# A two-layer graph kernel on eight cores: idle matmuls ahead of the first transposes, two groups rectified by ScalarE, x loaded first, new orders

## What was changed

24 idle matmuls (idle tile by idle tile, 254 columns, into a part of PSUM that nothing reads) run on TensorE before it waits for the identity matrix. Groups 2 and 4 of x are rectified by ScalarE (`rectify_x`, with `shift_x` on VectorE) and not by `norm_x` on VectorE. x group 1 is the first load of the queue after the core's own rows, ahead of y groups 0 and 1. All engines have new tables of beats; the work in them is otherwise the same.

```diff
@@ -23,7 +23,7 @@
 SPLIT_FROM = (12, 20)
 CENTRED = (0, 1)
 SPLIT = ()
-RECTIFIED_BY_ACT = ()
+RECTIFIED_BY_ACT = (2, 4)
 
 IN_PSUM = ()
 POOL_LOW = ()
@@ -31,95 +31,95 @@
 LOW_SLOTS = 5
 YT_SLOTS = 4
 Y_SLOTS = 4
-WARM_FIRST = 0
+WARM_FIRST = 24
 WARM_AGAIN = (0, 0, 0, 0)
 
 
 TENSOR_AT = dict(
-    scores=[3, 5, 8, 9, 10, 12, 15, 18, 21, 26, 27, 29, 30, 34, 36, 39, 45, 48, 49, 50, 51, 55, 56, 58, 59, 62,
-        63, 67, 68, 70, 72, 74],
-    turn_keys=[0, 4, 6, 7, 13, 14, 22, 24],
-    spread_rows=[1],
+    scores=[3, 5, 6, 9, 12, 13, 16, 19, 22, 26, 27, 29, 30, 33, 35, 37, 45, 48, 49, 50, 51, 55, 56, 58, 59, 62,
+        64, 65, 69, 70, 72, 73],
+    turn_keys=[1, 4, 7, 8, 15, 17, 21, 24],
+    spread_rows=[0],
     turn_q0=[2],
-    turn_att=[35, 46],
-    project=[37, 47],
-    turn_q1=[42, 52],
-    products=[11, 16, 17, 19, 20, 23, 25, 28, 31, 32, 33, 38, 40, 41, 43, 44, 53, 54, 57, 60, 61, 64, 65, 66,
-        69, 71, 73, 75, 76, 77, 78, 79],
+    turn_att=[36, 46],
+    project=[38, 47],
+    turn_q1=[43, 53],
+    products=[10, 11, 14, 18, 20, 23, 25, 28, 31, 32, 34, 39, 40, 41, 42, 44, 52, 54, 57, 60, 61, 63, 66, 67,
+        68, 71, 74, 75, 76, 77, 78, 79],
     keep_warm=[None, None, None, None],
 )
 
 SCALAR_AT = dict(
-    weights=[9, 11, 14, 16, 18, 24, 28, 29, 37, 40, 41, 44, 45, 51, 52, 55, 67, 68, 69, 70, 71, 75, 76, 77, 79,
-        81, 82, 83, 84, 85, 86, 87],
-    exps=[13, 15, 19, 21, 26, 27, 30, 31, 39, 42, 43, 46, 47, 53, 54, 56, None, None, None, None, None, None,
+    weights=[7, 10, 15, 16, 20, 22, 25, 34, 35, 39, 41, 44, 45, 49, 54, 55, 70, 71, 72, 74, 76, 77, 78, 79, 81,
+        83, 84, 85, 86, 87, 88, 89],
+    exps=[11, 12, 17, 18, 24, 26, 32, 37, 38, 42, 43, 46, 47, 51, 56, 57, None, None, None, None, None, None,
         None, None, None, None, None, None, None, None, None, None],
-    rectify_x=[None, None, None, None, None, None, None, None],
+    rectify_x=[None, None, 9, None, 19, None, None, None],
     split_x=[None, None, None, None, None, None, None, None],
     square_x=[None, None, None, None, None, None, None, None],
-    copy_keys=[3, 10, 12, 17, 22, 25, 33, 35],
-    copy_q0=[5],
-    split_q0=[6],
-    split_yT=[23, 32, 34, 36, 59, 60, 61, 63],
-    split_y=[0, 4, 20, 38, 49, 57, 65, 78],
-    square_y=[1, 2, 7, 8, 62, 73, 74, 80],
-    copy_att=[48, 64],
-    copy_att_T=[50, 66],
-    split_q1=[58, 72],
-    store=[88, 89],
+    copy_keys=[0, 8, 13, 14, 23, 28, 33, 36],
+    copy_q0=[4],
+    split_q0=[5],
+    split_yT=[21, 27, 29, 30, 59, 60, 64, 65],
+    split_y=[2, 3, 40, 48, 52, 61, 62, 66],
+    square_y=[1, 6, 31, 58, 68, 73, 80, 82],
+    copy_att=[50, 67],
+    copy_att_T=[53, 69],
+    split_q1=[63, 75],
+    store=[90, 91],
 )
 
 VECTOR_AT = dict(
-    mask=[29, 35, 36, 41, 44, 46, 50, 57, 58, 63, 66, 67, 71, 79, 81, 82, 99, 100, 104, 107, 108, 111, 112, 113,
-        117, 120, 121, 125, 126, 129, 130, 132],
-    low=[None, None, None, None, None, None, None, None, None, None, None, None, None, None, None, None, 102,
-        103, 106, 109, 110, 114, 115, 116, 119, 123, 124, 127, 128, 131, 133, 134],
-    stats_x=[0, 4, 8, 9, 11, 21, 23, 34],
-    var_x=[2, 7, 10, 12, 15, 26, 27, 37],
-    shift_x=[None, None, None, None, None, None, None, None],
-    centre_x=[1, 5, None, None, None, None, None, None],
-    norm_x=[None, None, 18, 19, 31, 32, 47, 48],
-    square_x=[3, 13, 22, 38, 40, 49, 51, 55],
-    ones_x=[17, 30, None, None, None, None, None, None],
-    low_keys=[None, None, 25, 33, 39, 42, 53, 54],
+    mask=[24, 26, 35, 38, 43, 48, 50, 57, 62, 65, 66, 67, 68, 72, 81, 82, 95, 99, 104, 106, 108, 111, 112, 113,
+        117, 118, 120, 121, 125, 126, 128, 131],
+    low=[None, None, None, None, None, None, None, None, None, None, None, None, None, None, None, None, 101,
+        102, 107, 109, 110, 114, 115, 116, 119, 122, 123, 124, 127, 129, 130, 132],
+    stats_x=[0, 5, 9, 16, 19, 21, 30, 31],
+    var_x=[2, 7, 11, 18, 20, 28, 32, 42],
+    shift_x=[None, None, 17, None, 33, None, None, None],
+    centre_x=[1, 8, None, None, None, None, None, None],
+    norm_x=[None, None, None, 22, None, 39, 44, 49],
+    square_x=[3, 12, 23, 29, 40, 45, 52, 54],
+    ones_x=[10, 15, None, None, None, None, None, None],
+    low_keys=[None, None, 27, 37, 41, 47, 53, 55],
     low_x=[None, None, None, None, None, None, None, None],
-    scale_x=[16, 20, 28, 43, 45, 52, 56, 59],
-    take_rows=[14],
+    scale_x=[13, 25, 34, 36, 46, 51, 56, 58],
+    take_rows=[4],
     make_q0=[6],
-    low_q0=[24],
+    low_q0=[14],
     square_y=[None, None, None, None, None, None, None, None],
-    low_yT=[60, 64, 65, 68, 84, 85, 86, 90],
-    low_y=[61, 62, 69, 74, 87, 88, 91, 118],
-    sum_1=[70, 89],
-    residual=[72, 92],
-    stats_1=[73, 93],
-    var_1=[75, 96],
-    centre_1=[76, 95],
-    square_1=[77, 97],
-    max_1=[78, 98],
-    make_q1=[80, 101],
-    low_q1=[83, 105],
-    half_1=[94, 122],
+    low_yT=[60, 61, 63, 64, 84, 85, 91, 92],
+    low_y=[59, 69, 70, 71, 73, 87, 88, 89],
+    sum_1=[74, 90],
+    residual=[75, 93],
+    stats_1=[76, 94],
+    var_1=[78, 97],
+    centre_1=[77, 96],
+    square_1=[79, 98],
+    max_1=[80, 100],
+    make_q1=[83, 103],
+    low_q1=[86, 105],
+    half_1=[133, 134],
     base_1=[135, 136],
     finish=[137, 138],
 )
...
 DMA_AT = dict(
-    load_x=[None, 3, 4, 5, 6, 7, 10, 11],
-    load_adj=[12, 13, 18, 19, 20, 21, 22, 23],
-    load_w=[2],
-    load_y=[0, 1, 8, 9, 24, 26, 27, 28],
-    load_yT=[14, 15, 16, 17, 25, 29, 30, 31],
+    load_x=[None, 0, 3, 5, 6, 7, 10, 11],
+    load_adj=[8, 13, 14, 18, 19, 20, 21, 24],
+    load_w=[9],
+    load_y=[1, 2, 17, 22, 23, 28, 29, 31],
+    load_yT=[4, 12, 15, 16, 25, 26, 27, 30],
 )
```

More of the change, by code:

```diff
@@ L107 @@
 POOL_AT = dict(
-    rstd_x=[1, 2, 3, 4, 7, 8, 9, 10],
-    inv_x=[0, 5, 6, 11, 12, 13, 14, 15],
-    inv_y=[16, 17, 20, 21, 22, 24, 25, 26],
+    rstd_x=[1, 2, 3, 4, 5, 9, 10, 12],
+    inv_x=[0, 6, 7, 8, 11, 13, 14, 15],
+    inv_y=[16, 17, 18, 21, 22, 24, 25, 27],
     low=[None, None, None, None, None, None, None, None, None, None, None, None, None, None, None, None, None,
         None, None, None, None, None, None, None, None, None, None, None, None, None, None, None],
-    len_1=[18, 23],
-    rstd_1=[19, 27],
+    len_1=[19, 23],
+    rstd_1=[20, 26],
 )
 DMA_AT = dict(
-    load_x=[None, 3, 4, 5, 6, 7, 10, 11],
-    load_adj=[12, 13, 18, 19, 20, 21, 22, 23],
-    load_w=[2],
-    load_y=[0, 1, 8, 9, 24, 26, 27, 28],
-    load_yT=[14, 15, 16, 17, 25, 29, 30, 31],
+    load_x=[None, 0, 3, 5, 6, 7, 10, 11],
[3 more added lines that the diff above has]
+    load_yT=[4, 12, 15, 16, 25, 26, 27, 30],
 )
```

## The computation

```
h = max(layernorm(x), 0)                       # x: 4096 x 128, adj: 4096 x 4096 of 0 and 1
y = norm(h, axis=-1)
A = exp(8 * tanh((h @ h.T / (y @ y.T)) * b / 8)) * adj
x = x + (A / sum(A, axis=-1)) @ h @ W.T + bias
h = max(layernorm(x), 0)
P = softmax(l2norm(h) @ l2norm(Y).T + (1 - adj) * -1e10)
x = x + 0.5 * (P @ Y) + 0.5 * h
```

## Where the time went without the edit

| | |
|---|---|
| time, median of 3 | 126.85 us (126.57 to 126.94) |
| the profiled execution | 127.36 us, slowest core's span 125.8 us |
| spans of the cores | 124.3 to 125.8 us |
| TensorE busy | 106.5 us (85%) |
| VectorE busy | 105.1 us (84%) |
| ScalarE busy | 88.6 us (70%) |
| GpSimd busy | 46.2 us (37%) |
| chain that ended last | PE 78%, DMA 5%, DVE 4%, issue 4%, ACT 3% |

### Its profile

The page is one execution under the profiler, slowest core; times in us unless marked ns, Lnnn a source line. Parts: engine busy times, 40 slices in busy tenths (PEclk is TensorE's granted clock), DMA queues, the critical chain, the costliest instruction groups (busy, mean ns, idle before and its releaser), DMA issues.

```text
span 125.8 us, 3301 instructions; the slowest of 8 cores (124.3 to 125.8 us)
## 1 busy us (share of the span) xinstructions
PE 106.5 (85%) x998; PEld 89.2 (71%) x998; DVE 105.1 (84%) x260; ACT 88.6 (70%) x218; POOL 46.2 (37%) x50
## 2 busy tenths in 40 slices
PE   0140799989999999999999998699999999998760
PEld 0120455367999998899899987489989876668660
DVE  0618999799999999695687996999999994999970
ACT  2780666999979879998899976889968628444000
POOL 4060833730640277710008981503900995000000
PEclk9999999999999999999999999999999999999998
DMA  2899999999999950270209400000000000000002
GB/s 52 204 244 247 309 247 300 272 358 318 339 310 318 310 214 0 26 232 3 83 3 183 156 0 0 0 0 5 3 5 0 0 5 0 5 3 0 0 0 89
DMA packets 7893, 15.22 MB, mean 121 GB/s; under 512 B 579, under 2 KB 4804, under 8 KB 6852
## 3 DMA queue, kind: packets, MB, share of 16 engines
q1 hardware_dynamic: 7440, 14.62, 39.8%
q10 hardware_dynamic: 436, 0.39, 0.9%
HBM read 14.75 MB, written 0.26 MB: 119 GB/s over the span
## 4 chain that ended last, share of the span: by engine, by line
PE 78%; DMA 5%; DVE 4%; issue 4%; ACT 3%; SPq 1%; DVEq 0%; ACTq 0%
PE O L436 23%; PE S L409 10%; PE S L411 9%; PE S L410 9%; PE S L399 7%; DMA rows<-x_keys 5%; PE O L441 5%; PE O L445 5%; PE O L443 4%; PE T L336 3%; ACT wts L552 2%; DVE wts_lo L762 1%; DVE wts L756 1%; PE T L366 1%; PE T L349 1%
## 5 line engine op out<-in xcount | busy, mean ns | idle before, releaser
L552 ACT ACTIVATE wts<-S,key_scale 128x256 f32<-128x256 f32 (+1 forms) x104 | 46.3, 539 | 14.5 <-PE S L411 9.7
L756 DVE TENSOR_TENSOR wts<-adj,wts 128x1024 f32<-128x1024 f32 x28 | 33.4, 1217 | 2.5 <-ACT wts L559 2.4
L436 PE MATMUL O<-rows,wts 128*128 128x129 f32 x256 | 30.3, 275 | 0.0
L436 PEld LDWEIGHTS O<-rows,wts 128*128 128x128 f32 x256 | 29.4, 191 | 0.4 <-issue 0.2
L409 PE MATMUL S<-q_T,keys 128*128 128x256 f16 (+1 forms) x96 | 27.8, 290 | 1.8 <-ACT wts L552 1.1
L930 POOL TENSOR_TENSOR roots<-moments,neg_half 128x4 f32<-128x4 f32 x16 | 19.0, 1199 | 28.2 <-DVE squares_x L672 17.1
L411 PE MATMUL S<-q_T,keys 128*128 128x256 f16 (+1 forms) x96 | 27.9, 290 | 0.0
L410 PE MATMUL S<-q_T,keys 128*128 128x256 f16 (+1 forms) x96 | 27.8, 290 | 0.0
L441 PE MATMUL O<-vals,wts 128*128 128x129 f16 x128 | 22.4, 221 | 1.3 <-DVE wts_lo L762 1.2
L445 PE MATMUL O<-vals,wts_lo 128*128 128x129 f16 x128 | 22.4, 219 | 0.0
L443 PE MATMUL O<-vals,wts 128*128 128x128 f16 x128 | 22.4, 218 | 0.0
(11 more groups left out here) (75 smaller groups left out, 131.0 us busy)
## 6 DMA issues: line engine op xcount, KB each, us to landing
adj<-adjT SPq DMA_DIRECT2D x8, 1024.0 KB, 19.7
y_rows<-y_keys SPq DMA_DIRECT2D x8, 256.0 KB, 3.8
y_T<-yT SPq DMA_DIRECT2D x8, 256.0 KB, 9.0
rows<-x_keys SPq DMA_DIRECT2D x7, 256.0 KB, 6.9
out<-x_res ACTq DMA_DIRECT2D x2, 128.0 KB, 2.5
x_res<-x_own SPq DMA_DIRECT2D x1, 128.0 KB, 2.8
x_res<-x_own ACTq DMA_DIRECT2D x1, 128.0 KB, 3.0
w_T<-WT SPq DMA_DIRECT2D x1, 64.0 KB, 5.4
```

The lines of the kernel that those rows point to most:

```text
L436: last = nc.tensor.matmul(o, wts[i % SLOTS][:, c], rows[:, t0 + j, 0:D + 1], start=first and j == 0 and u % HALF == 0, stop=final and j == ...
L552: last = nc.scalar.activation(e[:, c], S[i % 2][:, c], ACT.Exp if layer else ACT.Tanh, scale=key_scale[layer][:, t0 + j:t0 + j + 1])
L756: nc.vector.tensor_tensor(tiles(wts[i % SLOTS]), a, tiles(e), ALU.mult).then_inc(wts_ready, 1)
```

## Forecast, written ahead of the run

TensorE was taken to set the end, with VectorE close behind. First scores 3.1 us earlier and 2.3 us from the fast rate made 5.4 us; with some taken back, 122.0 us was predicted, range 120.0 to 124.5.

## Measured

Run time went down by 3.0%.

The changed kernel took 123.04 us (median of 4 runs, 122.83 to 123.63), the kernel before 126.89 us beside it (126.57 to 127.64). The ratio is 0.9696, with a 95% interval of 0.9642 to 0.975: faster by 3.0%.

The account below looks back on a forecast made before the run.

Parts of the forecast that it names:

- TensorE bounds, and an earlier start of the scores reaches the end: From first scores at 14.27 us to about 74: TensorE almost gapless, so gains before and in the scores reach the end.
- First scores 3.1 us earlier: Front of the kernel: x group 1 loaded first lands near 5 us, queries are copied near 11.1, scores start 3.1 us earlier.
- Another 2.3 us by the fast rate, if it survives the gaps: First scores and transposes: 24 idle matmuls bring the fast rate; surviving gaps of about 1 us, it gives 2.3 us.
- VectorE must keep up, and ScalarE can take two rectifications: After the front: VectorE starts its queue 3 us earlier and hands ScalarE two rectifications, 1.11 us and a maximum each.
- The last adjacency group, behind a y load that waits for VectorE, costs about 1 us: Load queue: the last adjacency group lands about 6 us after VectorE's late y work and may hold a mask about 1 us.
- The turn of the layers and the tail are reordered and not shorter: Between the layers, where TensorE waits for ScalarE, and at the end: work reordered but not shorter, no gain counted.

## Review

### Why the prediction was right in its total and wrong in how it got there

The main cause of the 3.85 us: the first score matmuls start 2.6 us earlier (13.9 to 11.3 us, median of the cores) and TensorE, which sets the pace, carries 2.3 us of that to the end of layer 0; and new orders around and in layer 1 shorten the rest by 1.85 us. With the new front but the old orders of layer 1 the kernel took 125.02 us beside 127.1, and with those orders too it took 123.04 beside 126.89.

- **TensorE bounds, and an earlier start of the scores reaches the end.** Right. In the kernel before with only x group 1 loaded first and the queries made before group 1 is centred, the first scores started 1.45 us earlier, the last product came 1.4 us earlier, and the time was 126.19 us beside 127.33. The new orders of the middle of layer 0 were not tried alone.
- **First scores 3.1 us earlier.** Right in kind; it measured 2.6 us. The early load counts for 0.7 us of it: with the load late again in the changed kernel, first scores started at 12.0 us, the last product came 0.8 us later and the time was 123.78 us beside 127.1. The rest is order: VectorE makes the queries before it centres group 1, and ScalarE copies them earlier. With only x group 1 loaded first and the queries made earlier, ScalarE's y work held the queries back from 9.2 us, when they were being turned, to first scores at 12.45.
- **Another 2.3 us by the fast rate, if it survives the gaps.** Wrong, and the largest miss. It did not survive. The idle matmuls did raise the granted clock, at 4.9 to 7.4 us on seven of eight cores, but it fell back to 0.50 at 9.2 to 11.7 us, after the idle gaps in front of the transposed queries and the first scores (2.52 and 0.84 us on one core), and was full again only at 15.1 to 17.6. From the start of the scores to the full clock the median core took 5.3 us, against 4.5 before. Without the 24 idle matmuls the kernel took 122.3 us beside 127.1, so they gave nothing. The Trainium skill, in "TensorE: Matmul & The Clock Gate", section "What's actually happening", calls the throttled state the default and activity what releases it; the trace agrees, as on one core the two groups of transposes took 0.66 and 0.63 us behind the idle matmuls and 1.09 us each without.
- **VectorE must keep up, and ScalarE can take two rectifications.** Right. Given back to VectorE, the two rectifications made ScalarE wait 1.4 us for VectorE from 22 to 30 us, on every core, and layer 0 was done at 72.6 instead of 71.05 us. The time was 124.08 us beside 127.33; its interval overlaps that of the change, so the cost rests on the stages.
- **The last adjacency group, behind a y load that waits for VectorE, costs about 1 us.** Right in size. VectorE had it 5.1 to 8.2 us after the load was issued, where the prediction had about 6, and stood 0.8 to 4.0 us for it on seven cores; asked for ahead of that y load, the kernel took 122.1 us beside 127.52. TensorE had other work, so the median core lost only 0.25 us, but the slowest lost 1 us.
- **The turn of the layers and the tail are reordered and not shorter.** Wrong, a gain put at nothing. The turn, from the end of layer 0 to the first products of layer 1, went from 9.75 to 9.15 us and the stretch from the first to the last product of layer 1 from 37.7 to 36.45. Before, TensorE waited twice, 1.2 us in all, for low parts of the weights, in an order of VectorE that had a y split and a small scaling among its last pieces; with the new orders of layer 1 alone these waits went, and the kernel took 126.11 us beside 127.1. They also went on seven of eight cores with the new front and the old orders of layer 1, where TensorE came to its products 1.0 us later than in the changed kernel. So the waits are shown as the loss before, and how the gain divides between the order of the last pieces and the point where TensorE enters them stays open.

That the total came out close is luck: 2.3 us never came, nor did 0.5 us of the earlier start, 1.85 us was not counted, and these nearly cancelled. The sum was loose as well: 126.85 us less 5.4 and plus about 1 is 122.45 us, and the forecast said 122.0, which takes only 0.55 us back. The forecast lay 1.04 us below the measured 123.04.

### What to carry to other kernels

Idle matmuls ahead of a stretch with gaps brought nothing here, since the clock had fallen again when the work came; look in the trace at the granted clock under that work, not under the idle matmuls, and at the durations of its matmuls, as the clock column prints 1.00 until a core's first record. A new order of a queue can hide a wait inside it: a load that must wait for an engine stops all loads behind it, so put what is needed next ahead of it. When the bound engine is nearly always busy, read the last steps one by one, as an order that makes the last operand earlier shortens the end although no work is removed.

### What the runs showed of the hardware

**A small GpSimd operation can stand for microseconds beside VectorE.** Of the GpSimd operations on 128x4 elements in the second half of the changed kernel (`y_ss`), four took 0.45 to 0.6 us on each core, and one took 8.3 to 8.4 us, the same one on all eight; in the kernel before, one took 6.0 us on all eight. GpSimd and then VectorE of the changed kernel, core 4:

```profile
90.40 8.37 POOL L942 TENSOR_SCALAR y_ss<-y_ss 128x4 f32<-128x4 f32 x1 [9.86 <-ACT squares_y_act L535]
...
101.38 0.59 POOL L942 TENSOR_SCALAR y_ss<-y_ss 128x4 f32<-128x4 f32 x1
```
```profile
87.23 3.49 DVE L756 TENSOR_TENSOR wts<-adj,wts 128x1024 f32<-128x1024 f32 x3
90.64 3.49 DVE L762 TENSOR_TENSOR wts_lo<-wts 128x1024 f16<-128x1024 f32 x3
94.05 2.35 DVE L756 TENSOR_TENSOR wts<-adj,wts 128x1024 f32<-128x1024 f32 x2
96.32 1.22 DVE L762 TENSOR_TENSOR wts_lo<-wts 128x1024 f16<-128x1024 f32 x1
97.45 1.22 DVE L756 TENSOR_TENSOR wts<-adj,wts 128x1024 f32<-128x1024 f32 x1
99.51 1.23 DVE L756 TENSOR_TENSOR wts<-adj,wts 128x1024 f32<-128x1024 f32 x1 [0.84 <-ACT wts L552]
```

The long one began while VectorE's operations on two tensors ran without a gap, and ended at 98.77 us, just when VectorE first paused (98.67 to 99.51). The Trainium skill, in "SBUF — State Buffer", section "SBUF: two separate sides", says that a GpSimd operation and a VectorE operation with two SBUF inputs take a shared pair of ports by an exclusive lock, each for its whole instruction; the trace agrees that one can hold off the other, but one VectorE instruction is 1.22 us here, and the 8.37 us cover seven of them. A missing gap is not enough for it either: the 0.59 us operation at 101.38 us ran while VectorE worked without a gap from 100.66 to 104.15 us. When GpSimd gets in between two instructions and when it does not, these traces do not show. No engine waited for it in the changed kernel. With the new front and the old layer 1, seven cores had no such stand (0.9 to 1.0 us for the same operation) and one had two in a row, 6.15 and 8.64 us, which held ScalarE for 3.3 us; it was the slowest core.

**The same start, another clock.** Of eight cores that run the same program, one of the changed kernel never reached the full clock ahead of the scores and the others reached it 2.5 us apart. In the four executions of each kernel the cores ended 2.8 to 4.0 us apart with the idle matmuls and 1.0 to 2.2 us apart without them, and only the last one counts.
